# Order of loads and slots of the segment scan in the head of a graph-attention kernel

**Profile.** The page is one execution under the profiler, slowest core; times in us unless marked ns, Lnnn a source line. Parts: engine busy times, 40 slices in busy tenths (PEclk is TensorE's granted clock), DMA queues, the critical chain, the costliest instruction groups (busy, mean ns, idle before and its releaser), DMA issues.

```text
span 4301.3 us, 90047 instructions
## 1 busy us (share of the span) xinstructions
PE 3579.0 (83%) x21236; PEld 3116.5 (72%) x21236; DVE 3102.0 (72%) x9417; ACT 2395.6 (56%) x5081; POOL 3069.2 (71%) x3233
## 2 busy tenths in 40 slices
PE   4588888888888888888888888888888888888868
PEld 3477777777777777777777677777777777777757
DVE  6567777777777777777777777777777777777756
ACT  5255555555555555555555555555555555555535
POOL 0777777777777777777777777777777777777745
PEclk9678878888888888888888988877888788888879
DMA  5633333334334343333433334333334333343334
GB/s 131 153 79 81 86 79 83 82 80 88 79 81 86 79 88 80 84 84 79 88 80 82 85 79 87 78 77 86 81 80 87 79 82 83 80 87 80 80 114 128
DMA packets 204876, 374.57 MB, mean 87 GB/s; under 512 B 74703, under 2 KB 138848, under 8 KB 196496
## 3 DMA queue, kind: packets, MB, share of 16 engines
q0 software_dynamic: 103136, 217.83, 23.7%
q1 hardware_dynamic: 100202, 154.02, 15.3%
q10 hardware_dynamic: 1282, 0.46, 0.1%
HBM read 346.20 MB, written 25.88 MB: 87 GB/s over the span
## 4 chain that ended last, share of the span: by engine, by line
PE 45%; issue 15%; DVE 14%; DMA 13%; POOL 9%; DVEq 3%; ACT 1%; SPq 1%; POOLq 0%; ACTq 0%
PE ps L544 28%; PE ps L496 12%; DMA work<-table_dram,meta 11%; POOL work L408 9%; DVE U L866 5%; DVE ext L769 1%; DVE work L846 1%; PE ps L597 1%; DVEq L853 1%; PE ps L598 1%; DVE suf L755 1%; DVE work L716 1%; DVEq L866 1%; DVE carry L778 1%; DVE ccomp L782 1%
## 5 line engine op out<-in xcount | busy, mean ns | idle before, releaser
L408 POOL DMA_INDIRECT work<-table_dram,meta x3125 | 2954.8, 946 | 1076.0 <-issue 918.8
L544 PE MATMUL ps<-work,selmem 128*128 128x133 f32 x12500 | 2163.8, 331 | 221.4 <-DVE U L866 118.1
L544 PEld LDWEIGHTS ps<-work,selmem 128*128 128x128 f32 x12500 | 1907.2, 231 | 360.3 <-DVE U L866 275.8
L866 DVE TENSOR_TENSOR U<-U,ps 128x266 f32 x3125 | 1327.2, 425 | 594.4 <-PE ps L544 492.8
L1063 ACT ACTIVATE selmem<-selmem 128x768 f32<-128x768 f32 x1125 | 895.3, 796 | 1297.0 <-PE ps L544 1270.4
L1057 ACT ACTIVATE selmem<-iota,ncrel 128x256 f32<-128x256 f32 x3125 | 1354.6, 493 | 1.2 <-issue 1.2
L496 PE MATMUL ps<-we,work 64*128 64x132 f32 x6250 | 1181.5, 328 | 40.2 <-DVE work L716 28.1
L496 PEld LDWEIGHTS ps<-we,work 64*128 64x128 f32 x6250 | 939.5, 219 | 224.9 <-issue 99.9
L716 DVE TENSOR_TENSOR work<-work,ps 128x396 f32<-128x396 f32 x1125 | 590.1, 525 | 213.9 <-DMA work<-table_dram,meta 209.6
L846 DVE TENSOR_TENSOR work<-work,ps 128x384 f32<-128x384 f32 x1125 | 576.4, 512 | 0.0
L530 PE MATMUL ps<-r,hot 1*128 1x4 f32 x250 | 60.2, 309 | 171.7 <-DVE r L822 165.7
(11 more groups left out here) (112 smaller groups left out, 1921.8 us busy)
## 6 DMA issues: line engine op xcount, KB each, us to landing
work<-in_ef SPq DMA_DIRECT2D x125, 800.0 KB
work<-table_dram,meta POOLq DMA_INDIRECT x3125
seg<-in_seg SPq DMA_DIRECT2D x125, 50.8 KB
neigh_dram<-U SPq DMA_DIRECT2D x1, 6272.0 KB, 25.3
U<-neigh_dram SPq DMA_DIRECT2D x24, 256.0 KB, 3.2
out_h<-selmem SPq DMA_DIRECT2D x24, 256.0 KB, 2.5
table_dram<-U SPq DMA_DIRECT2D x4, 1320.0 KB, 7.1
meta<-in_meta SPq DMA_DIRECT2D x125, 37.5 KB
```

What stands on the lines that cost most here:

```text
L408: pool.indirect_dma_start(G[q][:, t, 0:TW], None, table, bass.IndirectOffsetOnAxis(ap=meta_sb[q][:, t:t + 1], axis=0)).then_inc(s_gat[q][c ...
L544: mm = pe.matmul(agg_ps[t % 3][:, b * UW:(b + 1) * UW], sel[cc % 3][:, t - cc * CT, b * P:(b + 1) * P], G[pe_slot[0]][:, t, :], start=True ...
L866: dve.tensor_tensor(two, two, agg_ps[t % 3][:, 0:2 * UW], ALU.add).then_inc(s_acc, 1)
```

**Timings so far.**

| | before |
|---|---|
| median of 3 runs | 4306.51 us |
| profiled execution | 4303.38 us, span 4301.3 us |
| TensorE busy | 83% of the span |
| VectorE, GpSimd busy | 72%, 71% |
| ScalarE busy | 56% |
| mean granted TensorE clock | 0.826 |
| first gather of the loop issued from | 113.88 us after the start |

**Computes.**

```python
def _L0_gnn_ref(nfeats, efeats, src, dst, W_proj_w, W_proj_b, attn_vec, W_out_w, W_out_b, ln_gamma, ln_beta):
    N = nfeats.shape[0]                  # 12500; D = 128, efeats is 400000 x 64
    H, D = attn_vec.shape                # 4, 32
    x = jnp.concatenate([nfeats[src], efeats], axis=1)
    x_proj = (x @ W_proj_w.T + W_proj_b).reshape(-1, H, D)
    e = jnp.sum(x_proj * attn_vec, axis=-1)
    emax = jax.ops.segment_max(e, dst, num_segments=N)
    ex = jnp.exp(e - emax[dst])
    denom = jax.ops.segment_sum(ex, dst, num_segments=N)
    alpha = ex / denom[dst]
    m = (x_proj * alpha[:, :, None]).reshape(-1, H * D)
    h_neigh = jax.ops.segment_sum(m, dst, num_segments=N)
    h = jax.nn.relu((h_neigh + nfeats) @ W_out_w.T + W_out_b)
    mu = jnp.mean(h, axis=-1, keepdims=True)
    var = jnp.mean((h - mu) ** 2, axis=-1, keepdims=True)
    return (h - mu) * jax.lax.rsqrt(var + 1e-05) * ln_gamma + ln_beta
h = jnp.maximum(_layernorm(x, axis=-1), 0.0)
x = x + _L0_gnn_ref(h, edge_attr_64, src, dst, ...)
```

**Patch.**

`x` is loaded in seven pieces that grow (4, 4, 8, 16, 20, 24 and 22 blocks) instead of five (4, 20, 20, 20 and 34). SyncE waits for the weights behind the first 8 blocks instead of the first 24. The bias row and the four weights of the tail move from ScalarE's queue to SyncE's, the former behind the second piece, the latter behind all of `x`. `dq` is loaded behind 32 blocks instead of 24, as 112 rows and 13 rows. The comparison, scan, offsets and transposes of the segment numbers move to slots 7, 8, 10 and 14 (from 1, 2, 5 and 8), the small weight operations on VectorE one slot later, and the table is stored in pieces of two groups instead of five.

```diff
-        x_cuts = [0] + list(range(GRP, max(NC - 4 * GRP, GRP + 1), 5 * GRP)) + [NC]
+        x_cuts = sorted({min(c, NC) for c in (0, GRP, 2 * GRP, 4 * GRP, 8 * GRP, 13 * GRP, 19 * GRP)} | {NC})
         x_piece = [max(i for i in range(len(x_cuts) - 1) if x_cuts[i] <= g * GRP) for g in range(NG)]
         s_x = [sem(f"s_x{i}") for i in range(len(x_cuts) - 1)]
-        t_cuts = sorted(set(range(0, NG, 5)) | {NG - 1, NG})
+        t_cuts = sorted(set(range(0, NG, 2)) | {NG - 1, NG})
+        DQ_PIECE = min(3, len(x_cuts) - 2)
+        dq_cuts = [0, NS // 16 * 16, NS] if NS % 16 and NS > 16 else [0, NS]
         WLOADS = 9
...
-        SCAN_SLOT, BASE_SLOT, IDS_SLOT = 2, 5, 8
+        SCAN_SLOT, BASE_SLOT, IDS_SLOT = 8, 10, 14
         SLOTS = max(NG + 4, IDS_SLOT + NBT + 1)
...
                 load_nodes(sp, h, x_cuts[i], x_cuts[i + 1], s_x[i])
                 if i == 1:
+                    sp.dma_start(bias[:, 0:D], b_proj.to_broadcast([P, D])).then_inc(s_w, 16)
                     sp.wait_ge(s_w, 16 * WLOADS)
-                    sp.dma_start(dq_v[0:NS, :], dq).then_inc(s_dq, 16)
+                if i == DQ_PIECE:
+                    for r0, r1 in zip(dq_cuts, dq_cuts[1:]):
+                        sp.dma_start(dq_v[r0:r1, :], dq[r0:r1, :]).then_inc(s_dq, 16)
+            sp.dma_start(wo[:], wo_t).then_inc(s_wd, 16)
+            sp.dma_start(bo[:], b_out).then_inc(s_wd, 16)
+            sp.dma_start(gam[:], gamma.to_broadcast([P, D])).then_inc(s_wd, 16)
+            sp.dma_start(bet[:], beta.to_broadcast([P, D])).then_inc(s_wd, 16)
...
-                if sl in (0, 1):
-                    weight_columns(sl)
+                if sl in (1, 2):
+                    weight_columns(sl - 1)
...
                 if sl == SCAN_SLOT - 1:
-                    dve.wait_ge(s_dq, 16)
+                    dve.wait_ge(s_dq, 16 * (len(dq_cuts) - 1))
                     dve.tensor_tensor(st_v[0:NS, :], dq_v[0:NS, 1:SE + 1], dq_v[0:NS, 0:SE],
                                       ALU.not_equal).then_inc(s_first, 1)
...
             act.dma_start(we[:, 0:D], w_t[D:D + ED, :]).then_inc(s_w, 16)
-            act.dma_start(bias[:, 0:D], b_proj.to_broadcast([P, D])).then_inc(s_w, 16)
-            act.dma_start(wo[:], wo_t).then_inc(s_wd, 16)
-            act.dma_start(bo[:], b_out).then_inc(s_wd, 16)
-            act.dma_start(gam[:], gamma.to_broadcast([P, D])).then_inc(s_wd, 16)
-            act.dma_start(bet[:], beta.to_broadcast([P, D])).then_inc(s_wd, 16)
             act.wait_ge(s_h0, 1)
```

**Predicted.** VectorE was taken to pace the head, standing 18.81 us for `dq`. Last table rows 17.7 us earlier, perhaps 1 us from stores, 2 us allowed for late `dq`: 4306.5 - 16.5 = 4290 us, between 4283 and 4299.

**Outcome.** The kernel needs nearly the same time, 0.47% less.

| | before | after |
|---|---|---|
| median, compared runs on one chip | 4303.4 us (11 runs, 4296.67 to 4316.34) | 4289.16 us (11 runs, 4272.6 to 4295.97) |
| ratio to before, 95% interval | | 0.9953, 0.9934 to 0.9973 |
| profiled execution, its span | 4303.38, 4301.3 us | 4292.08, 4290.3 us |
| mean granted clock of the profiled execution | 0.826 | 0.811 |
| last bias add of the table ends | 106.23 us | 89.17 us |

The ratio stands for a saving of 20 us and its interval for 12 to 28; the medians lie 14.2 us apart. The head gave 19.4 us (114.77 less 95.40). The 113.88 us in the table ahead of the prediction is where the chain of waits frees GpSimd for that issue; the gather itself starts at 114.77 us, and every kernel is read there from now on.

A forecast was written before the change was run, and what follows sets the result against it.

The forecast's parts named there:

- 20 of 26 passes: In the head, behind the scan: 20 passes left, 20 x 2.31 + 4.4 = 50.6 us.
- a late `dq`: In the head: an allowance of 2 us, taken off the saving, in case `dq` lands later.
- wait 18.81 us for `dq`: In the head: VectorE only waits 18.81 us in its second pass, until `dq` has landed at 30.40 us.
- The weights were put at 9 us: Loads in the head: with fewer blocks queued ahead, the weights land near 9 us instead of 11.50.
- `dq` was put at 24 to 26 us: Loads in the head: 3.2 MB behind the weights at 218 to 290 GB/s take 11 to 15 us.
- The scan was to end near 38 us: VectorE in the head: comparison, pass 8 and scan end near 38 us; last table rows near 88.5 instead of 106.24.
- The rate of a pass: VectorE in the head: about 2.31 us per pass, without the one holding the 4.53 us operation beside GpSimd's subtraction.
- VectorE paces everything: In the head: VectorE sets the pace throughout; 26 passes take 64.45 us from 41.79 to 106.24 us.
- The shorter last stores: End of the head: they may save another 1 us of the 5.44 us the first indices wait in the queue.
- the slow outcome: `dq` still at 132 GB/s saves some 4 us; loop rounds 0.1 us longer, 125 times, give about 4315 us; chance 0.04.
- six passes run while `dq` travels: In the head: comparison moves to pass 7 and scan to pass 8, so six passes fill the wait; no work removed.

**Why the prediction was right, and where it was sized wrongly.**

**The cause.** The kernel became 0.47% faster (ratio 0.9953, 0.9934 to 0.9973) because VectorE, on whose moments the rest of the head waits, no longer stands 17.1 us for the destinations `dq`: six more passes (VectorE's work on one node group each) are done before the scan of the segment numbers ends, and the first gather of the loop is issued at 95.40 us instead of 114.77. With the slots alone put back, loads and stores as in the new kernel, it was issued at 104.90 us. With nothing but 40 us of idle scanning added to the changed kernel's head, its end came 35 to 37 us later, to within about 15 us, so what the head saves does reach the end.

**Step by step.** The prediction took VectorE's wait for `dq` out of the head, left 20 of 26 passes behind the scan, and added small terms for the stores and for a late `dq`.

- VectorE was said to wait 18.81 us for `dq`. That is the length of the transfer in the chain of waits; VectorE itself stood for 17.1 us of it. The forecast was not counted from this number.
- The weights were put at 9 us instead of 11.50; they had landed by 7.4 us, when the first operations on them start. That bought nothing by itself: the passes behind them then waited for `x`.
- `dq` was put at 24 to 26 us, from its size and the rate of the queue's good stretches. The terms as given, 9 us and 11 to 15 us, add up to 20 to 24. With the slots put back, so that VectorE stands and waits for it, it landed at 23.60 us. The comparison began at 26.36 us, after pass 7 and with no wait.
- The scan was to end near 38 us and leave 20 passes of 50.6 us, with the last table rows near 88.5 us. Pass 9 started at 38.41 us, and the passes took 50.8 us, to 89.17: 17.1 us saved where 17.7 was forecast. The rate of a pass read from the kernel before, about 2.31 us, held.
- "VectorE paces everything" did not hold for the later passes. ScalarE was busy without a gap from 65 to 100 us before and from 60 to 85 us after, while VectorE was busy for 55% to 92% of each 5 us of them, so 2.31 us is not VectorE's own cost. The forecast came out all the same, since a pass that VectorE does earlier lets ScalarE start earlier too: ScalarE's waits for VectorE's moments fell from 32.7 to 18.5 us. Less work for VectorE in these later passes would not have shortened them; that is argued from the traces, no run tried it.
- The shorter last stores were put at 1 us and gave 2.3: with pieces of five groups put back, the first gather came at 97.68 us instead of 95.40, though the last table rows came as early (89.23 and 89.17 us). This term was too small, since it was taken as a share of the wait of the first indices and not from the whole way from the last bias add to the first gather, 8.54 us before and 6.23 after.
- Two us were taken off for a late `dq`, which was not late. With that and the stores, the head gave 19.4 us and not 16.5 (the terms as given, 17.7 + 1 - 2, make 16.7).
- For the slow outcome, `dq` as slow as before, the saving was put at some 4 us, though the prediction's terms (9 us, and 3.2 MB at 132 GB/s, then comparison, one pass, scan and 20 passes) leave about 10. With `dq` loaded as one transfer again the head still gave 15.0 us (first gather at 99.80 us instead of 114.77).
- That the median of 4289.16 us lies within 1 us of the forecast of 4290 is luck. The forecast took 16.5 us from 4306.5; the kernel before stood at 4303.4 us in the comparison, the head gave 2.9 us more than forecast, and executions of the new kernel spread over 23 us.

**What the reasoning had too simple.** It said that six passes run while `dq` travels, as if moving the slots were enough. Moving the slots alone in the kernel before brought the first gather forward by 3.7 us only: pass 6 then stood 12.77 us for the piece of `x` behind `dq`. The loads and stores without the slots brought 9.9 us (2.3 us is what the stores alone are worth in the new kernel), all of it together 19.4, which is 5.8 us more than the two halves. The slots need the blocks of those passes to be there ahead of `dq`, and the loads need a VectorE that has other work until `dq` lands.

**What the two pieces of `dq` do.** Loaded as one transfer of 125 rows, in an otherwise unchanged new kernel, it landed at 30.12 us, and the first gather came 4.4 us later; in two pieces it landed at 23.60 us with the slots put back and before 26.36 us in the new kernel. In the tail of the single transfer two to three tenths of the 16 DMA engines were busy at 87 to 151 GB/s; with 112 and 13 rows it was eight or nine tenths nearly throughout. The Trainium skill, on the page "DMA: Bandwidth & Descriptors", section "Why a DMA increments its semaphore by 16 and not by 1", says that such a transfer is spread over the largest number of engines, up to 16, that divides the slowest dimension of both sides. By that rule, as an estimate, 125 rows take 5 engines, 112 take 16 and 13 take 13; 5 of 16 is 0.31, and the two to three tenths of the trace agree.

**What stays open.** Against the kernel before, totals and first gathers do not match to better than 10 to 20 us in either direction. The kernel with the slots put back was 9.9 us earlier at the first gather and not measurably faster (1.0000, 0.9977 to 1.0023); a second comparison of the changed kernel gave 0.9919 (0.9891 to 0.9948), 15 us better than its head. In the first comparison the head's 19.4 us fits the total: the ratio of 0.9953 stands for 20 us. The first gather of the changed kernel came at 95.40 us in one execution and at 94.59 in another, so the head's gain is good to about 1 us, though only one execution of the kernel before was traced. Part of the scatter goes with the mean granted clock: the loop of the very same code was 3981.3 us long at 0.811 and 3962.8 at 0.821, and over 11 executions of the new kernel the time differed on average by some 14 us between those at 0.822 or above and those below. What sets the loop's length from kernel to kernel was not found.

**What to carry to other kernels.**

Work that needs a late load belongs behind as much independent work as its load takes, and that work's own data must be ahead of it in the queue: slots and order of loads are one change, and either alone brought about half of it or less here. Read the gain of a change to the head at the event where the head hands over (here the first gather), and compare totals only for the direction, since a loop of 4 ms may scatter by as much as the head saves. Look at how many DMA engines a transfer keeps busy. Where most idle, as with 125 rows here, cutting it into a multiple of 16 rows and a rest can pay, even with other transfers in the queue: here it was worth 4.4 us at the first gather. And ask which engine is without a gap in each stretch: taking a wait from one engine shortened the head although another set the pace of its later part.

**What the runs showed of the hardware that was not expected.**

- A slow transfer on few DMA engines also holds up the next one in its queue: in the kernel before with the later slots, the 20 blocks behind the 125-row `dq` were issued at 10.95 us and landed at 34.13 us, although most of the 16 engines idled. SyncE's issue of the next piece behind them took 18.37 us, where the pieces before took 0.45 to 0.85. The DMA view of 14 to 36 us has two to four tenths busy in the slices before that:

```profile
DMA  9989999999986423222333322223333849999999
```

- A VectorE operation on 128x4 elements took 4.52 us instead of 0.13 beside GpSimd's subtraction of 5.53 us, in whichever slot the subtraction came (52.34 us before, 46.31 after). It ended as the subtraction did, at 50.83 and 50.81 us after. Its size was known from the kernel before; that it moves with the subtraction was not.
- Two executions of the same code had loops of 3981.3 and 3962.8 us, a difference of 18.5 us, nearly the whole gain of this change, at mean granted clocks of 0.811 and 0.821.
